# A wait for the first batch's exponentials ahead of GpSimd's second batch of gathers, in a four-layer graph network

## The chip, the cores and the metric

The kernel runs on one core of a Trainium2 chip. The metric is the device time of one execution in microseconds (us), lower being better. The profile is one execution of the same program, taken by the hardware profiler. The engines are named as in the profile: PE is TensorE, PEld its weight loads, DVE is VectorE, ACT is ScalarE, POOL is GpSimd and SP is SyncE. Each engine works through its own instructions in order and waits on semaphores for the others.

## The reference

Four graph layers are added to a residual `x` of 3750 nodes by 256 features. Each is fed with a normalised, rectified copy of `x`. The graph has 63750 edges, sorted by destination. The layer that the change touches is the first, graph attention with 8 relation types and 4 heads:

```python
feat_all = jnp.einsum('ni,rhid->rnhd', inputs, conv_weights)
feat_src_e = feat_all[edge_type, edge_src]
feat_dst_e = feat_all[edge_type, edge_dst]
el = jnp.sum(feat_src_e * attn_l[edge_type], axis=-1)
er = jnp.sum(feat_dst_e * attn_r[edge_type], axis=-1)
e = jax.nn.leaky_relu(el + er, negative_slope=LEAKY_SLOPE)
m = jax.ops.segment_max(e, edge_dst, num_segments=N_NODES)
ex = jnp.exp(e - m[edge_dst])
denom = jax.ops.segment_sum(ex, edge_dst, num_segments=N_NODES)
alpha = ex / denom[edge_dst]
h = jax.ops.segment_sum(alpha[..., None] * feat_src_e, edge_dst, num_segments=N_NODES)
```

The layers behind it are a graph convolution with a cluster softmax, a message layer with an edge network and a three-layer perceptron, and a mean over neighbours.

## The kernel before

The edges are cut into T = 500 tiles of 128, and the tiles into NS = 25 batches of NB = 20. A table of all node features under all relation types (`feat_d`) is written to memory first. The attention stage then runs batch by batch, and four engines share it:

- POOL runs `gather_feat`: one indirect DMA for each tile t fetches the 128 source rows of that tile (256 features and 4 attention terms each) from `feat_d` into `RING`, a buffer of three batches. The semaphore `rows_in[b % 3]` counts what has landed of batch b. From tile 60 on, a gather waits until the sum of the tile 60 places earlier is done, since it takes that tile's place in the ring. Behind the gathers POOL waits for the zeroing of the adjacency matrix `a_d` and then issues 499 scatters into it, each of them held back by the sums too (`agg_ps`).
- DVE runs the softmax of a batch in four pieces, `soft_in`, `soft_local`, `soft_rows` and `soft_shift`. `soft_in(b)` waits for all 20 gathers of batch b. For batch 0 the four run one after the other ahead of the loop. In the loop over batch b DVE adds each tile's product into `SUMS`, and the pieces for batch b + 1 are set between the adds, ahead of tiles 0, 4, 7 and 10.
- ACT takes the exponentials (`soft_exp`), copies them, turned by PE, into `EXT` (`soft_take`), which adds 1 to the semaphore `ex_sb`, and scales the gathered rows of the batch, 80 pieces of 64 columns (line 576). The exponentials of batch b + 1 stand in its queue ahead of the scaling of tile 14 of batch b, the copy behind tile 18.
- PE turns small matrices for the softmax and runs `gat_sum(b, k)`: seven matrix products that sum a tile's scaled rows by destination. It writes one of four PSUM banks, so it can be four tiles ahead of DVE's adds (`added`).

Since `soft_in(b + 1)` is what DVE does first in the loop over batch b, these two lines set the order around the change:

```python
SOFT_DVE = {0: soft_in, 4: soft_local, 7: soft_rows, 10: soft_shift}
dve.wait_ge(rows_in[b % 3], 16 * NB * (b // 3 + 1))
```

The first gather waits until the whole table has been written. SP zeroes `a_d` a piece at a time, each piece after 15 more sums, and later loads the edge attributes, also behind the sums. The edge network, the scatters and all layers behind them follow from there.

Of the kernel before, what the change touches and what calls it, by code (L numbers as in the profile page):

```python
# [46 lines left out]
def gnn(nc, x, src, dst, edge_attr, edge_type, conv_w, attn_l, attn_r, h_bias, gcn_w, gcn_b, cluster,  # L47
# [23 lines left out]
    NB = 20  # L71
# [15 lines left out]
    with ExitStack() as ctx:  # L87
# [3 lines left out]
        def sem(name):  # L91
            return ctx.enter_context(nc.semaphore(name))
# [153 lines left out]
        def s(name):  # L246
            if name not in S:
                S[name] = sem(name)
            return S[name]
# [210 lines left out]
        @block.gpsimd  # L460
        def _(pool):
            step = Steps(pool, s("pool_steps"))
            step(pool.memset(IDENT[:, :], 0.0))
            pool.affine_select(out=IDENT[:, :], in_=IDENT[:, :], compare_op=ALU.not_equal, fill=1.0, base=0,
                               pattern=[[-1, P]], channel_multiplier=1).then_inc(s("const_ready"), 1)
            pool.iota(IOTA[:, :], pattern=[[1, P]], base=0, channel_multiplier=0,
                      allow_small_or_imprecise_dtypes=True).then_inc(s("const_ready"), 1)
            pool.iota(IOTP[:, :], pattern=[[P, 2]], base=0, channel_multiplier=1,
                      allow_small_or_imprecise_dtypes=True).then_inc(s("const_ready"), 1)

            def gather_feat(table):

                for t in range(T):
                    if t >= 3 * NB:
                        pool.wait_ge(s("agg_ps"), t - 3 * NB + 1 + 20)
                    pool.indirect_dma_start(  # L476
                        RING[:, t // NB % 3, t % NB, :], None, table,
                        bass.IndirectOffsetOnAxis(ap=IDXST[:, t:t + 1], axis=0),
                    ).then_inc(rows_in[t // NB % 3], 16)

            pool.wait_ge(s("n0_tp"), NT)
            step(pool.memset(SEL, 0.0))
            step(pool.affine_select(out=SEL[:, 0, :], in_=SEL[:, 0, :], compare_op=ALU.not_equal, fill=1.0, base=NB,
                                    pattern=[[-NB, P]], channel_multiplier=1))
            for c in range(2):
                v = SEL[:, 1 + c, :].rearrange("p (h n) -> p h n", h=2)
                step(pool.affine_select(out=v, in_=v, compare_op=ALU.not_equal, fill=1.0, base=-2 * NB * c,
                                        pattern=[[-NB, 2], [0, DH]], channel_multiplier=1))
            pool.memset(EXT, 1.0).then_inc(s("sel_ready"), 1)
            pool.wait_ge(s("dve_mark"), DVE_MARKS["er_all"])  # L490
            step(pool.iota(TCOL, pattern=[[1, T]], base=0, channel_multiplier=0, allow_small_or_imprecise_dtypes=True))
            pool.memset(ZRO, 0.0).then_inc(s("zero_ready"), 1)
            pool.wait_ge(s("idx_ready"), 2)
            for i in range(2):
                pool.wait_ge(s(f"stage_out{i}"), 16 * NJ)
            gather_feat(feat_d.rearrange("n (r d) -> (n r) d", r=R))

            pool.wait_ge(s("a_zero"), 16 * NT)
            for t in range(TR):
                if t % MOST == 0:  # L500
                    pool.wait_ge(s("dve_mark"), DVE_MARKS["adj_ready" if t else "adj_most"])
                if t < BESIDE_GAT:
                    pool.wait_ge(s("agg_ps"), 20 + T - BESIDE_GAT + t)
                else:
                    pool.wait_ge(s("agg_ps"), 20 + T + t - BESIDE_GAT)
                pool.indirect_dma_start(  # L506
                    a_d.rearrange("n (w o) -> (n w) o", o=1), bass.IndirectOffsetOnAxis(ap=IDXS[:, t:t + 1], axis=0),
                    VAL[:, t:t + 1], None,
                ).then_inc(a_set[t % 4], 16)
            pool.wait_ge(s("l3_d"), 7 * (NJ - 1) + 1)  # L510
            pool.memset(SG, 0.0).then_inc(s("acc_zero"), 1)  # L511
# [1360 lines left out]
```

## Time and profile before

| | us |
|---|---|
| median of 3 executions | 3461.85 |
| fastest, slowest of them | 3460.49, 3472.3 |
| profiled execution, its time | 3469.55 |
| profiled execution, its span from the first to the last instruction | 3467.7 |

The granted TensorE clock is 0.936 of full speed in the mean over the span. The span is what the rows below are taken from. Times in a row count from the span's start, so a row at 445.19 us lies 445.19 us behind the first instruction.

### The profile page before, as it was taken

To read this page: it belongs to the slowest core of one execution; us is meant where nothing else is said; L and a number is where in the kernel's file an instruction comes from. 1 tells how busy PE (TensorE), PEld (TensorE's weight loads), DVE (VectorE), ACT (ScalarE), POOL (GpSimd) and SP (SyncE) were. 2 spreads that over 40 slices of the span, in tenths; PEclk is the share of its full clock that TensorE was granted. 3 is DMA by queue.
4 is the path that set the end of the run, shared out by engine and by line. 5 is a ranking of instruction groups with operands and counts; after the bars stand their busy time and mean duration, and the time that the engine had idled before them with its cause. 6 is when DMAs were issued, how large, how long until landed. Compare 5 with 4: busy or idle time off the path is not lost.

```text
span 3467.7 us, 51054 instructions
## 1 busy us (share of the span) xinstructions
PE 3036.1 (88%) x15920; PEld 1905.8 (55%) x15984; DVE 1974.8 (57%) x5774; ACT 1222.0 (35%) x3509; POOL 997.3 (29%) x1015
## 2 busy tenths in 40 slices
PE   2999668888888999999627899989999999999998
PEld 2554335555555799999502444445555555545545
DVE  6576658888888777665301543335555555522334
ACT  1222247666676544443200310014444444410000
POOL 0000277766664777777730000000000000000000
PEclk6899879999999999999768699999999999999999
DMA  5354445544452111111038233330000000022232
GB/s 119 104 173 168 148 132 159 159 150 146 147 161 78 24 33 35 33 30 30 12 121 291 65 115 101 104 105 6 5 5 6 6 5 5 23 81 78 77 103 78
DMA packets 232496, 296.61 MB, mean 86 GB/s; under 512 B 120614, under 2 KB 156891, under 8 KB 228187
## 3 DMA queue, kind: packets, MB, share of 16 engines
q1 hardware_dynamic: 187995, 195.19, 18.8%
q0 software_dynamic: 39968, 66.75, 7.4%
q10 hardware_dynamic: 4320, 31.95, 2.3%
q8 instruction: 118, 1.93, 0.2%
q14 instruction: 95, 0.78, 0.1%
HBM read 220.38 MB, written 73.40 MB: 85 GB/s over the span
## 4 chain that ended last, share of the span: by engine, by line
PE 61%; DVE 18%; issue 7%; DMA 4%; POOL 3%; ACT 3%; DVEq 3%; SPq 0%
PE PS L1096 15%; PE PS L926 14%; PE PS L912 6%; PE PS L899 6%; PE PS L807 5%; PE PS L758 4%; DMA BG<-a_d 3%; DVE SUMS L1477 3%; PE PS L876 3%; DVE SUMS L1475 2%; DVE OHB L1441 2%; DVE BG L1622 2%; DVEq L1491 2%; POOL a_d L506 2%; POOL BG L476 1%
## 5 line engine op out<-in xcount | busy, mean ns | idle before, releaser
L506 POOL DMA_INDIRECT a_d<-VAL,IDXS x499 | 500.5, 1003 | 182.2 <-issue 114.3
L1096 PE MATMUL PS<-BG,SL 128*128 128x512 f32 (+1 forms) x1440 | 538.4, 530 | 12.1 <-ACT SL L672 12.1
L476 POOL DMA_INDIRECT BG<-feat_d,IDXST x500 | 485.3, 971 | 194.4 <-issue 109.5
L576 ACT ACTIVATE BG<-BG,SL 128x64 f32<-128x64 f32 x2000 | 482.0, 335 | 0.0
L1096 PEld LDWEIGHTS PS<-BG,SL 128*128 128x128 f32 x1440 | 276.6, 195 | 251.5 <-issue 222.4
L511 POOL MEMSET BG<- 128x7680 f32 x1 | 6.5, 6499 | 1293.6 <-DVE MV L1754 1293.6
L876 PE MATMUL PS<-OHB,BG 128*128 128x128 f32 x2000 | 370.6, 310 | 0.0
L876 PEld LDWEIGHTS PS<-OHB,BG 128*128 128x128 f32 x2000 | 272.2, 197 | 116.1 <-issue 116.1
L1475 DVE TENSOR_TENSOR SUMS<-SUMS,PS 128x384 f32 x500 | 275.8, 552 | 62.5 <-PE PS L758 45.7
L912 PE MATMUL PS<-OHB,AL 128*128 128x128 f32 x2000 | 296.2, 276 | 3.8 <-ACT AL L594 2.4
L1559 DVE TENSOR_TENSOR SUMS<-SUMS,PS 128x256 f32 x500 | 209.8, 420 | 145.3 <-PE PS L912 140.5
L912 PEld LDWEIGHTS PS<-OHB,AL 128*128 128x128 f32 x2000 | 279.1, 192 | 17.4 <-DVE OHB L1447 3.2
L899 PE MATMUL PS<-W1A,BG 65*128 65x256 f32 x1000 | 259.0, 381 | 0.0
L874 PE MATMUL PS<-OHB,SL 128*5 128x128 f32 x1000 | 197.2, 280 | 64.4 <-ACT BG L576 43.8
L807 PE MATMUL PS<-SUMS,BG 128*128 128x512 f32 x480 | 232.7, 614 | 4.9 <-DVEq L1333 4.9
L758 PE MATMUL PS<-IDENT,SUMS 128*128 128x128 f32 (+4 forms) x736 | 173.7, 272 | 71.4 <-DVE SUMS L1401 40.6
L659 ACT ACTIVATE SM<-SM,EPSC 128x1 f32<-128x1 f32 x60 | 17.7, 294 | 539.7 <-DVE SM L1715 539.7
L926 PE MATMUL PS<-AL,BG 128*128 128x512 bf16 (+1 forms) x906 | 192.9, 369 | 4.8 <-DVE SUMS L1678 3.0
L926 PE MATMUL PS<-AL,SUMS 128*128 128x512 bf16 (+1 forms) x893 | 188.5, 365 | 5.6 <-DVE X L1826 3.2
L672 ACT ACTIVATE SL<-PS,COL 128x128 f32<-128x128 f32 x480 | 173.7, 475 | 25.9 <-PE PS L758 25.9
L899 PEld LDWEIGHTS PS<-W1A,BG 65*128 65x128 f32 x1000 | 171.2, 191 | 13.9
L1033 PE MATMUL PS<-BG 128*30 128x512 bf16 (+1 forms) x270 | 81.1, 390 | 109.6 <-DMA BG<-a_d 103.8
(276 smaller groups left out, 4228.3 us busy)
## 6 DMA issues: line engine op xcount, KB each, us to landing
BG<-a_d SPq DMA_DIRECT2D x171, 256.0 KB, 4.3
AL<-a_d SPq DMA_DIRECT2D x137, 256.0 KB, 2.6
a_d<-SUMS SPq DMA_DIRECT2D x30, 1088.0 KB, 5.2
feat_d<-SUMS ACTq DMA_DIRECT2D x30, 1040.0 KB, 4.9
BG<-rel_d SPq DMA_DIRECT2D x100, 160.0 KB, 3.1
BG<-in_edge_attr_dram SPq DMA_DIRECT2D x124, 128.0 KB
SUMS<-a_d SPq DMA_DIRECT2D x52, 256.0 KB, 2.6
BG<-feat_d,IDXST POOLq DMA_INDIRECT x500, 2.8
```

Source lines behind the costliest of these rows:

```text
L476: pool.indirect_dma_start(RING[:, t // NB % 3, t % NB, :], None, table, bass.IndirectOffsetOnAxis(ap=IDXST[:, t:t + 1], axis=0),).then_inc ...
L506: pool.indirect_dma_start(a_d.rearrange("n (w o) -> (n w) o", o=1), bass.IndirectOffsetOnAxis(ap=IDXS[:, t:t + 1], axis=0), VAL[:, t:t + 1 ...
L576: last = act.activation(v, v, ACT.Copy, scale=EXT[:, b % 2, k, 1 + q:2 + q])
L758: return pe.transpose(out_ap, in_ap, IDENT[0:k, 0:k])
L807: last = pe.matmul(PS[:, 4 + q, :], HT[:, c, t * P:(t + 1) * P], WALL[:, c, q * 512:(q + 1) * 512], start=(c == 0), stop=(c == 1))
L876: last = pe.matmul(PS[:, bank, (c + 1) * P:(c + 2) * P], RING[:, b % 3, k, c * P:(c + 1) * P], OH[:, k % 10, :], start=True, stop=True)
L899: last = pe.matmul(PS[:, 4 + q, k * D:(k + 1) * D], EAT[v % 2][:, 2 * q + k, :], W1A[:, :], start=True, stop=True)
L912: last = pe.matmul(PS[:, AGG_BANKS[k], c * P:(c + 1) * P], HM[v % 2][:, k, c * P:(c + 1) * P], OH[:, 4 * (v % 2) + k, :], start=True, stop ...
L926: last = pe.matmul(PS[:, 4 * (g % 2) + 2 * c + o // 512, 0:m], lhs(t, part)[:, c * P:(c + 1) * P], rhs[:, o:o + m], start=(t == 0 and part ...
L1096: last = pe.matmul(PS[:, to + q, 0:width], lhs[:, i, c, :], w[:, c, q * width:(q + 1) * width], start=(c == 0), stop=(c == kc - 1))
L1475: add = tt(a, a, PS[:, AGG_BANKS[n % 4], 0:3 * P].rearrange("p (a n) -> p a n", a=3), ALU.add)
L1559: add = tt(a, a, PS[:, AGG_BANKS[k], 0:D].rearrange("p (a n) -> p a n", a=2), ALU.add)
```

## The change

POOL waits once more: ahead of tile 20, the first of the second batch, it waits until `ex_sb` is 1, which is when ACT has copied the exponentials of batch 0 into `EXT`. The two lines added shift the later lines of the file by two.

```diff
             def gather_feat(table):
 
                 for t in range(T):
+                    if t == NB:
+                        pool.wait_ge(s("ex_sb"), 1)
                     if t >= 3 * NB:
                         pool.wait_ge(s("agg_ps"), t - 3 * NB + 1 + 20)
                     pool.indirect_dma_start(
```

On POOL, from the last constants of the set-up to the first scatters, this stood before (x59 is a run of like instructions; what an instruction waits for stands in brackets):

```order
L491 IOTA SUMS 128x500 [waits dve_mark]
L492 MEMSET SUMS 128x2176 [waits pool_steps]
L476 DMA BG<-feat_d,IDXST 128x260 [waits stage_out1,stage_out0,idx_ready]
L476 DMA BG<-feat_d,IDXST 128x260 x59
L476 DMA BG<-feat_d,IDXST 128x260 [waits agg_ps] x440
L506 DMA a_d<-VAL,IDXS 16711680x1 [waits agg_ps,dve_mark,a_zero]
```

And this stands in the same place of POOL's queue now:

```order
L493 IOTA SUMS 128x500 [waits dve_mark]
L494 MEMSET SUMS 128x2176 [waits pool_steps]
L478 DMA BG<-feat_d,IDXST 128x260 [waits stage_out1,stage_out0,idx_ready]
L478 DMA BG<-feat_d,IDXST 128x260 x19
L478 DMA BG<-feat_d,IDXST 128x260 [waits ex_sb]
L478 DMA BG<-feat_d,IDXST 128x260 x39
L478 DMA BG<-feat_d,IDXST 128x260 [waits agg_ps] x440
L508 DMA a_d<-VAL,IDXS 16711680x1 [waits agg_ps,dve_mark,a_zero]
```

The run of 59 gathers behind the first is cut in two: 19 go out as before, the 20th behind the first waits for `ex_sb`, and 39 more stand behind it. No instruction changes its place, and the other engines' queues are the same.

## Rows read from the trace of the kernel before

**Rows 1.** The page, part 4: the chain that ended last, by engine.

```profile
PE 61%; DVE 18%; issue 7%; DMA 4%; POOL 3%; ACT 3%; DVEq 3%; SPq 0%
```

**Rows 2.** The chain of waits, 400 to 560 us: start, length, what.

```profile
442.32 0.94 POOL BG L476
443.57 0.95 POOL BG L476
...
467.36 2.78 DMA BG<-feat_d,IDXST
471.75 0.36 DVE SUMS L1477 x2
```

**Rows 3.** Timeline of DVE: start, length, line, operation, idle time before and its end.

```profile
445.19 0.30 DVE L1399 TENSOR_TENSOR SUMS<-BG,AL 128x80 f32<-128x80 f32 x1 [16.71 <-DMA BG<-feat_d,IDXST]
...
450.85 0.29 DVE L1436 TENSOR_TENSOR SUMS<-PS,SUMS 80x128 f32<-80x128 f32 x1
...
470.24 0.29 DVE L1399 TENSOR_TENSOR SUMS<-BG,AL 128x80 f32<-128x80 f32 x1 [16.80 <-DMA BG<-feat_d,IDXST]
...
497.19 0.30 DVE L1399 TENSOR_TENSOR SUMS<-BG,AL 128x80 f32<-128x80 f32 x1
```

**Rows 4.** Waits, 445 to 1112 us: who for whom, total, times, longest.

```profile
DVE SUMS L1399 <- DMA BG<-feat_d,IDXST: 33.5, 2, 16.8
```

**Rows 5.** Timeline of ACT, batches 0 and 1.

```profile
455.07 0.32 ACT L563 ACTIVATE SL<-PS 128x80 f32<-128x80 f32 x1 [2.24 <-PE PS L862]
455.42 13.46 ACT L576 ACTIVATE BG<-BG,SL 128x64 f32<-128x64 f32 x56
485.42 0.31 ACT L559 ACTIVATE SUMS<-SUMS 80x129 f32<-80x129 f32 x1 [16.54 <-DVE SUMS L1436]
```

**Rows 6.** Timeline of PE around 1081 us: the sum behind a late gather.

```profile
1081.20 0.42 PE L758 MATMUL PS<-IDENT,SUMS 128*128 128x128 f32 x1
```

**Rows 7.** Timeline of POOL: a gather that waited, and the first scatter.

```profile
1081.90 0.94 POOL L476 DMA_INDIRECT BG<-feat_d,IDXST  x1 [2.83 <-PE PS L758]
...
1113.07 0.99 POOL L506 DMA_INDIRECT a_d<-VAL,IDXS  x1 [25.83 <-PE PS L758]
```

**Rows 8.** Timeline of POOL: last gather of batch 2, first of batch 3.

```profile
492.37 0.95 POOL L476 DMA_INDIRECT BG<-feat_d,IDXST  x1 [0.30 <-issue]
493.62 0.95 POOL L476 DMA_INDIRECT BG<-feat_d,IDXST  x1 [0.30 <-issue]
```

**Rows 9.** Timeline of PE in batch 0: products of single tiles, one pause.

```profile
457.20 1.22 PE L876 MATMUL PS<-OHB,BG 128*128 128x128 f32 x4
...
470.87 0.43 PE L758 MATMUL PS<-IDENT,SUMS 128*80 128x128 f32 x1 [7.25 <-DVE SUMS L1401]
...
472.76 1.22 PE L876 MATMUL PS<-OHB,BG 128*128 128x128 f32 x4
...
476.46 0.71 PE L876 MATMUL PS<-OHB,BG 128*128 128x128 f32 x4
```

**Rows 10.** Window: bounds, length, PE, PEld, DVE, ACT, POOL, clock, DMA, GB/s.

```profile
456.60:462.30 5.70, 5.61 (x21) 3.41 (x21) 0.00 (x0) 5.70 (x25) 4.23 (x5) 0.50 0.40 110
```

**Rows 11.** Timeline of POOL and DVE around 415 us: POOL's row.

```profile
415.11 7.88 POOL L476 DMA_INDIRECT BG<-feat_d,IDXST  x1 [0.30 <-issue]
```

**Rows 12.** The same stretch, DVE's row.

```profile
414.01 8.16 DVE L1378 TENSOR_TENSOR X<-X,SL 128x7680 f32<-128x7680 f32 x1
```

**Rows 13.** Timeline of DVE, 1085 to 1112 us: softmax of batch 23.

```profile
1088.64 0.29 DVE L1399 TENSOR_TENSOR SUMS<-BG,AL 128x80 f32<-128x80 f32 x1
...
1103.09 0.29 DVE L1436 TENSOR_TENSOR SUMS<-PS,SUMS 80x128 f32<-80x128 f32 x1
```

**Rows 14.** Windows from one batch's exponentials to the next, columns as above.

```profile
485.40:512.20 26.80, 23.13 (x154) 14.98 (x154) 24.05 (x83) 19.52 (x82) 20.33 (x22) 1.00 0.61 192
...
907.00:937.00 30.00, 26.10 (x154) 17.21 (x154) 24.05 (x83) 19.60 (x83) 19.04 (x21) 0.89 0.52 164
...
1103.40:1130.50 27.10, 23.13 (x154) 14.98 (x154) 24.01 (x83) 19.55 (x83) 12.85 (x14) 1.00 0.01 1
```

## The prediction

> **What bounds the kernel now.** I read the chain of waits first. On it PE holds most of the span and POOL 3% [rows 1], so a change to POOL's gathers matters only where they are on that 3%. The chain of the attention stage's start shows where: it runs through the gathers, one behind the other, from the first of batch 0 to the last of batch 1, then through that gather's landing, and goes to DVE and PE from there [rows 2]. DVE's timeline and its waits say the same from the other side. DVE starts the softmax of batch 0 at 445.19 when its gathers have landed, is through with it at 451.14, and starts that of batch 1 at 470.24 after 16.80 us of idle time; these two are all its waits for gathers, 33.5 us [rows 3, 4]. Batch 2's softmax, at 497.19, waits for none. So in this kernel POOL is the bound up to 470.24 and has a lead behind it.
>
> **What the change adds.** One wait on POOL, ahead of tile 20, and no work on any engine. The wait ends when ACT's copy ends, at 455.07 + 0.32 = 455.39 [rows 5]. Before, tile 20 was issued at 443.57 [rows 2], so the wait isn't met on arrival: at 1.25 us a gather (443.57 to 467.36 are 19 steps) ten of the batch were already out by then.
>
> POOL wakes a little after the copy. The nearest row is a late gather that waited for PE: the sum ended at 1081.20 + 0.42 = 1081.62 and the gather began at 1081.90, 0.28 us later [rows 6, 7]. I take 0.28; the ends are 0 and 0.6, twice that row, since the waker here is ACT. Tile 20 thus starts at 455.67, which is 12.10 us later than before.
>
> The chain behind it: 19 steps of 1.25 us and a landing of 2.78 us, as before [rows 2], since the same instructions run with the same queue behind them. That puts the softmax of batch 1 at 470.24 + 12.10 = 482.34. What was hidden before, the 10.20 us from 445.19 to 455.39 that DVE, PE and ACT need for batch 0, lay beside POOL's gathers; now it stands in a row with them. The rest of the 12.10, less than 2 us, is the landing of batch 0 and the wake.
>
> **Who waits behind it.** On POOL all later gathers and the scatters stand behind the wait. DVE meets the missing batch as the first thing in its loop, so all adds of batch 0 stand behind it. PE can go four tiles ahead of the adds and then stops, as it did before, when it stood 7.25 us [rows 9]. ACT had scaled 14 tiles (56 pieces) from 455.42 on and then stood 16.54 us for the softmax of batch 1 [rows 5]; its stand grows by the same 12.10. Nobody among them can work ahead to make it up: what could be done early was done early before.
>
> **Where the next stall would come.** Batch 2's last gather started at 492.37 and, with the same landing, was there at 495.15; DVE wanted it at 497.19 [rows 3, 8]. The margin is 2.04 us. Both ends move by 12.10, so it stays. Batch 3's first gather, at 493.62, needs the sum of tile 0, whose products ended near 458.4 [rows 9]. Behind that the attention stage, the zeroing, the scatters (the first at 1113.07, after 25.83 us of waiting [rows 7]) and the later layers all follow from the sums, so the delay goes to the end undiminished.
>
> **PE's clock.** The first tiles of batch 0 ran at half clock (granted 0.50, the level of 1.2 GHz), 1.22 us for the four products of a tile [rows 9, 10]. After the pause of 7.25 us the products are at 1.22 again, and at 0.71 two tiles on. A pause of some 19 us therefore meets a clock that is at the lower level already, and the restart costs what it did. The bound is one more slow tile: its four products cost 1.22 - 0.71 = 0.51 more, all seven by the same measure 0.9. I take 0. The Trainium skill, "TensorE: Matmul & The Clock Gate", Part 1, knows two levels only, with idleness leading to the lower; the trace agrees in its 1.22 before and after the pause.
>
> **A rule that speaks for the change.** First the rows. POOL and DVE do hold each other up here: a gather that began at 415.11 took 7.88 us, beside a DVE addition with both inputs in SBUF that ran 8.16 us from 414.01 [rows 11, 12], while the later ones take 0.95 [rows 8]. If it worked the other way too, batch 0's softmax would gain from POOL's silence. The rows of DVE speak against that: its first operation took 0.30 us at 445.19, with POOL's second gather of batch 1 in progress (443.57 + 1.25 = 444.82, and 0.95 long), and 0.29 us at 1088.64, when POOL stood still (from 1087.24 to 1113.07); the last one took 0.29 both times [rows 3, 7, 13]. So the gain is 0. The Trainium skill, "SBUF — State Buffer", section "SBUF: two separate sides", says that the pair of ports shared by the two engines is locked for a whole instruction by whichever comes first, for a DVE operation with two SBUF inputs only against a GpSimd operation that reads SBUF. By that, each of the seven such operations in the softmax could have stood behind a gather; the rows show none that did.
>
> **The sum.** 455.39 + 0.28 - 443.57 = +12.10 us, from +11.8 (no wake) to +13.3 (wake 0.6 and a slow tile). Against the profiled execution, 3469.55, this gives 3481.7; against the median of the three others, 3461.85, it gives 3474.0. The four executions before lie from 3460.49 to 3472.3 with a mean of 3466.0, so the shown median stands at their low end, and 3466.0 + 12.1 = 3478.1. I forecast between the last two: **3476 us**, 0.4% above the median. About 0.5%, 17.3 us here, is what a measurement of this kernel tells from no change, so this is a loss that may just not be told.
>
> **Rivals.**
> 1. *The slow batches fall otherwise, and it ends slower by more than 0.5%.* From one batch's exponentials to the next the stage takes between 26.5 and 30.0 us; there are 23 such stretches (the first, the longest and the last are shown), 12 with the clock at 1.00 all through (mean 26.9) and 11 with it between 0.88 and 0.94 (mean 29.3) [rows 14]. The place is PE's pause ahead of tile 14. Which batches fall slow may be drawn anew when the stage starts 12 us later; a batch more costs 2.4 us. From 3476, two more pass 3479.2 (3461.85 + 17.3); four more give 3485.6. For it: the executions before differ by 12 us. Against: it can as well go the other way, three fewer giving 3469.
> 2. *The delay is taken up behind.* Then the time is 3462 to 3466. For it: POOL has a lead later on. Against: rows 2 and 4 have DVE waiting for exactly these gathers, and I find nothing downstream with a start of its own.
> 3. *The softmax of batch 0 gets faster without the gathers* (the rule on the port). Seven operations of DVE with up to 0.95 us each, 6.7 in all, would leave +5.4: 3461.85 + 5.4 = 3467.3, or 3471 by the mean. Against: the equal durations above. Even all of the 10.20 us gained would leave about +2, so the change can't come out faster in this way.
> 4. *The wait does nothing.* That is excluded by 443.57 against 455.39.
>
> **How the numbers follow.** The shift of about 12 with the usual scatter: 0.65. Rival 1: 0.20. Rival 2: 0.07. Rival 3: 0.08. The range reaches from 3464 (rival 3 in most of its width, half of rival 2) to 3487 (four to five more slow batches); the likeliest case alone spans 3470 to 3482. Slower by over 0.5%: all of rival 1 and the upper tenth of the likeliest, 0.27. Faster by over 0.5% would take more than 29 us back, only the clock could do that, 0.02. Within 0.5%: 0.71.
>
> **What would show it.** In the changed kernel's trace the first gather of batch 1 should start at 455.7, not 443.6, with about 12 us of idle time released by ACT's copy; DVE's softmax of batch 1 at about 482.3 with 29 us of idle time ahead, that of batch 2 at about 509.3 without a wait for a gather; the first scatter and the end some 12 us later. The chain of waits should go from batch 0's landing over DVE, PE and ACT to POOL. I would be wrong if batch 0's softmax took clearly less than 10.2 us, if batch 2 waited for its gathers, or if the later batches changed their lengths by more than the clock explains.

## The result, and the profile after

The changed kernel takes 3475.82 us in the median of 18 executions (3469.35 to 3490.98), the kernel before 3462.89 in the median of 18 of its own beside them (3454.32 to 3473.24). The ratio is 1.0044 with a 95% interval of 1.0031 to 1.0057, which is a loss of 15.2 us (10.7 to 19.7) on 3463; the two medians themselves differ by 12.9 us. That is the sign that was forecast, and the time lies in the range. The loss is 0.44%, below the 0.5% named there, though its interval reaches 0.57%. The profiled execution of the changed kernel took 3479.7 us, with a span of 3477.9.

The page's part 4 of the changed kernel, the chain by engine, is nearly that of [rows 1]; ACT now stands ahead of POOL.

```profile
PE 61%; DVE 18%; issue 7%; DMA 4%; ACT 3%; POOL 3%; DVEq 3%; SPq 0%; ACTq 0%
```

The chain of waits at the start of the attention stage answers to [rows 2] (start, length, what). There the gathers followed each other without a break, 442.32 to 443.57. Here the last gather of batch 0 lands, and the whole softmax of batch 0 stands on the chain before the next gather (`...` marks rows left out):

```profile
442.21 2.75 DMA BG<-feat_d,IDXST
445.05 0.30 DVE SUMS L1401
...
451.07 1.28 ACT L561
...
454.92 0.33 ACT SL L565
455.50 0.94 POOL BG L478
...
479.23 2.79 DMA BG<-feat_d,IDXST
482.11 0.31 DVE SUMS L1401
```

POOL's timeline has the pause itself ahead of the first gather of batch 1, then the last gather of batch 2 and the first scatter:

```profile
455.50 0.94 POOL L478 DMA_INDIRECT BG<-feat_d,IDXST  x1 [12.35 <-ACT SL L565]
...
504.21 0.94 POOL L478 DMA_INDIRECT BG<-feat_d,IDXST  x1 [0.30 <-issue]
...
1121.62 0.99 POOL L508 DMA_INDIRECT a_d<-VAL,IDXS  x1 [25.83 <-PE PS L760]
```

ACT's timeline has the copy that ends the pause. It also shows that the row of 1.28 us in the chain above is the loading of ACT's function table, which lay beside the gathers before and is paid now:

```profile
451.07 1.28 ACT L561 ACT_TABLE_LOAD   x1 [28.18 <-DVE SUMS L1438]
...
454.92 0.32 ACT L565 ACTIVATE SL<-PS 128x80 f32<-128x80 f32 x1 [2.24 <-PE PS L864]
...
497.36 0.31 ACT L561 ACTIVATE SUMS<-SUMS 80x129 f32<-80x129 f32 x1 [28.62 <-DVE SUMS L1438]
```

DVE's timeline answers to [rows 3], with the first operation of the softmax of batches 0, 1 and 2 and the last one of batch 0:

```profile
445.05 0.29 DVE L1401 TENSOR_TENSOR SUMS<-BG,AL 128x80 f32<-128x80 f32 x1 [16.64 <-DMA BG<-feat_d,IDXST]
...
450.71 0.29 DVE L1438 TENSOR_TENSOR SUMS<-PS,SUMS 80x128 f32<-80x128 f32 x1
...
482.11 0.30 DVE L1401 TENSOR_TENSOR SUMS<-BG,AL 128x80 f32<-128x80 f32 x1 [28.82 <-DMA BG<-feat_d,IDXST]
...
510.63 0.30 DVE L1401 TENSOR_TENSOR SUMS<-BG,AL 128x80 f32<-128x80 f32 x1
```

The table of waits answers to [rows 4]: still two waits of DVE for gathers, and one of them 12.0 us longer.

```profile
DVE SUMS L1401 <- DMA BG<-feat_d,IDXST: 45.5, 2, 28.8
```

From the softmax of batch 0 to that of batch 1 it was 470.24 - 445.19 = 25.05 us before and is 482.11 - 445.05 = 37.06 now. I use this distance below, since it is free of what happens before and behind it.

### The profile page after: what moved, and what is told of

It is laid out like the page before. It is cut to its first block, busy times and chain, and to the rows that moved or that the text cites. A ratio compares the mean times of both kernels' runs of the same rounds, so it can differ in the third digit from the quotient of the medians.

```text
span 3477.9 us, 51054 instructions
## 1 busy us (share of the span) xinstructions
PE 3038.0 (87%) x15920; PEld 1907.9 (55%) x15984; DVE 1974.2 (57%) x5774; ACT 1222.0 (35%) x3509; POOL 997.2 (29%) x1015
## 4 chain that ended last, share of the span: by engine, by line
PE 61%; DVE 18%; issue 7%; DMA 4%; ACT 3%; POOL 3%; DVEq 3%; SPq 0%; ACTq 0%
PE PS L1098 15%; PE PS L928 14%; PE PS L914 6%; PE PS L901 6%; PE PS L760 4%; PE PS L809 4%; DVE SUMS L1479 3%; DMA BG<-a_d 3%; PE PS L878 3%; DVE SUMS L1477 2%; DVE OHB L1443 2%; DVE BG L1624 2%; DVEq L1493 2%; POOL a_d L508 2%; POOL BG L478 1%
```

## The experiments

Theory: up to batch 1 the gathers, one behind the other, are the path, so whatever holds them up there is paid one for one; behind that they have a lead. Rivals: a pause costs a fixed price, since it draws the clock's slow batches anew; any pause of the gathers is paid; or it is hidden once DVE has work.

**The pause five tiles later.**

```diff
-                    if t == NB:
+                    if t == NB + 5:
                         pool.wait_ge(s("ex_sb"), 1)
```

> The same wait on the first exponentials, but ahead of tile 25 and not of tile 20. Theory (the wait's length is put into the chain of gathers one for one): tile 25 went out at 449.87 us in the kernel before and would go out near 455.6 now, 5.8 us later, so the time is 3463 + 5.8 = 3469 us, a ratio of 1.0017, and the softmax of batch 1 starts near 476.0 us. Rival (a pause there costs a fixed price, because it draws the clock's slow batches anew): as much as the change itself, 3476 to 3478 us.

Measured: 3470.82 us, ratio 1.0024 (1.0005 to 1.0044), 8 us. DVE's timeline, softmax of batches 0 and 1:

```profile
447.40 0.29 DVE L1401 TENSOR_TENSOR SUMS<-BG,AL 128x80 f32<-128x80 f32 x1 [16.71 <-DMA BG<-feat_d,IDXST]
478.25 0.29 DVE L1401 TENSOR_TENSOR SUMS<-BG,AL 128x80 f32<-128x80 f32 x1 [22.61 <-DMA BG<-feat_d,IDXST]
```

The distance is 478.25 - 447.40 = 30.85 us, 5.80 more than before, which is the theory's 5.8. The time has 5.8 us in its interval and doesn't rule out the rival's 13 (1.0038).

**A longer pause.**

```diff
-                        pool.wait_ge(s("ex_sb"), 1)
+                        pool.wait_ge(s("msg_ready"), 10)
```

> The wait ahead of tile 20 is made longer: it is on the tenth scaled tile of batch 0 (ACT reaches it near 465.1 us) in place of the first exponentials (455.4 us). Theory (one for one): tile 20 goes out near 465.3 us, 21.8 us later than in the kernel before, the softmax of batch 1 starts near 492.0 us, and the time is 3463 + 21.8 = 3485 us, a ratio of 1.0063. Rival (fixed price): 3476 to 3478 us. Rival (part of a longer wait is taken up behind): between the two.

Measured: 3485.24 us, ratio 1.0056 (1.0036 to 1.0077), 19.4 us. POOL and DVE in their timelines, first gather of batch 1 and softmax of batches 0 and 1:

```profile
463.57 0.94 POOL L478 DMA_INDIRECT BG<-feat_d,IDXST  x1 [22.04 <-ACT BG L578]
```

```profile
443.44 0.29 DVE L1401 TENSOR_TENSOR SUMS<-BG,AL 128x80 f32<-128x80 f32 x1 [16.68 <-DMA BG<-feat_d,IDXST]
490.26 0.30 DVE L1401 TENSOR_TENSOR SUMS<-BG,AL 128x80 f32<-128x80 f32 x1 [38.58 <-DMA BG<-feat_d,IDXST]
```

The distance is 46.82 us, 21.77 more than before. So DVE's start follows the pause one for one here too. By this run's time alone a fixed price of 13 us stays in the interval (1.0038). Set beside the run before, which was measured in the same series, it falls: the executions with the longer pause are 9.6 us slower in the mean (3.7 to 15.0, an estimate by resampling the executions) and 14.4 in the median, where a fixed price gives none. One for one gives 16.0, at the upper edge, so by the times the size stays rough.

**A pause in the middle of the stage.**

```diff
+                    if t == 240:
+                        pool.wait_ge(s("agg_ps"), t - 3 * NB + 1 + 20 + 10)
```

> A pause of about the same length as that of the change, but in the middle of the stage: ahead of tile 240 POOL waits for a sum that lies 10 tiles further on than the one it would need, about 10 x 1.35 = 13.5 us. Theory (gathers are on the path only up to batch 1 and have a lead of some 20 tiles afterwards): no change, 3463 us, ratio 1.000, and no wait of DVE for gathers in the middle of the stage. Rival (any pause of the gathers of this length is paid): +13.5 us, 3476 us, ratio 1.004.

Measured: 3466.42 us, ratio 1.0003 (0.9988 to 1.0019). POOL's timeline and the waits of DVE:

```profile
734.34 0.94 POOL L478 DMA_INDIRECT BG<-feat_d,IDXST  x1 [13.70 <-PE PS L760]
```

```profile
DVE SUMS L1401 <- DMA BG<-feat_d,IDXST: 33.5, 2, 16.9
```

POOL stood 13.70 us, longer than in the change, and DVE's waits for gathers are those of the kernel before, 33.5 us in two. It costs nothing that shows, and 13.5 us (1.0039) is excluded. So a pause of POOL isn't paid as such; its place decides.

**DVE's long addition out of POOL's way.** The forecast rests on the gathers being the path at the start. Then shortening them must pay too.

```diff
-            step(tt(X[:, :, :], X[:, :, :], bc(HB.unsqueeze(1), [P, NT, D]), ALU.add))
 ...
             def attention_out(t):
 
+                step(tt(X[:, t, :], X[:, t, :], HB, ALU.add))
```

> No pause. In the kernel before, DVE's addition of the bias to all of X (8.16 us, both inputs in SBUF) runs beside the fourth gather, which takes 7.88 us in place of 0.95. Here that addition is taken away from the start and done tile by tile, 30 additions of 256 columns, when a tile's attention output is added in the edge network's stage. Theory (the first 40 gathers are the path, and DVE's long addition holds POOL up): the fourth gather takes about 1 us, the softmax of batch 0 starts near 438.3 us and that of batch 1 near 463.3 us, and the time is 3463 - 6.9 = 3456 us, ratio 0.998. Rival (DVE's additions delay the edge network's stage, 30 x 0.3 = 9 us): 3463 to 3465 us, no gain. Rival (the gather was long for another reason): the softmax of batch 0 stays at 445.2 us.

Measured: 3454.83 us, ratio 0.9965 (0.9946 to 0.9984), 12 us faster (5.5 to 18.7, which holds the 6.9 expected). POOL's timeline, the first gather and the fourth, which was [rows 11], and DVE's, softmax of batches 0 and 1:

```profile
405.94 1.12 POOL L476 DMA_INDIRECT BG<-feat_d,IDXST  x1 [0.47 <-issue]
...
413.01 0.95 POOL L476 DMA_INDIRECT BG<-feat_d,IDXST  x1 [0.30 <-issue]
```

```profile
436.45 0.29 DVE L1398 TENSOR_TENSOR SUMS<-BG,AL 128x80 f32<-128x80 f32 x1 [16.70 <-DMA BG<-feat_d,IDXST]
461.46 0.29 DVE L1398 TENSOR_TENSOR SUMS<-BG,AL 128x80 f32<-128x80 f32 x1 [16.78 <-DMA BG<-feat_d,IDXST]
```

The softmax of batch 0 starts at 436.45, 30.51 us behind the first gather (405.94) in place of 445.19 - 407.90 = 37.29 in the kernel before, so 6.78 us came back, and 6.9 were expected. The distance to batch 1 is 461.46 - 436.45 = 25.01, as before. The 30 additions in the edge network's stage, 0.42 us each, cost nothing that shows, so the first rival falls, and with the gather's 0.95 the second.

**The same addition in short pieces, at its old place.**

```diff
-            step(tt(X[:, :, :], X[:, :, :], bc(HB.unsqueeze(1), [P, NT, D]), ALU.add))
+            for t in range(NT):
+                step(tt(X[:, t, :], X[:, t, :], HB, ALU.add))
```

> No pause. The bias is added to X at the same place as in the kernel before, but in 30 additions of 256 columns (about 0.42 us each) in place of one of 7680. Theory (POOL is held up only while one DVE instruction runs, so short ones let it in between): no gather of batch 0 takes more than about 1.5 us behind the second, the softmax of batch 0 starts 4 to 6 us earlier against the first gather than in the kernel before (37.3 us behind it there), and the time is 5 us less, ratio 0.9985. Rival (what counts is DVE's work in all): gathers are slow by 8 us in sum, the distance stays 37.3 us, ratio 1.000 or more.

Measured: 3462.84 us, ratio 0.9987 (0.9968 to 1.0006). The timelines of POOL and of DVE:

```profile
410.15 4.47 POOL L476 DMA_INDIRECT BG<-feat_d,IDXST  x1 [1.02 <-DMA feat_d<-SUMS]
...
416.67 1.06 POOL L476 DMA_INDIRECT BG<-feat_d,IDXST  x1 [0.30 <-issue]
418.03 1.07 POOL L476 DMA_INDIRECT BG<-feat_d,IDXST  x1 [0.31 <-issue]
```

```profile
415.56 13.73 DVE L1379 TENSOR_TENSOR X<-X,SL 128x256 f32<-128x256 f32 x30
...
442.32 0.29 DVE L1400 TENSOR_TENSOR SUMS<-BG,AL 128x80 f32<-128x80 f32 x1 [6.72 <-DMA BG<-feat_d,IDXST]
```

Beside 13.73 us of additions, more than the 8.16 in one piece, a gather takes 1.07 us and not 7.88. The softmax of batch 0 starts at 442.32, 32.17 us behind the first gather (410.15), 5.12 less than before. The comparison isn't quite alike: here the first gather met DVE's other long instruction (4.47 us), in the kernel before the second, and the third gather starts 6.52 us behind the first in place of 5.47. So it is the length of one DVE instruction that holds POOL up, not DVE's work in all. The time doesn't show it: its interval holds both the 5 us and no change.

**DVE adds ten tiles ahead of batch 1's softmax, with the change.**

```diff
+            SOFT_DVE_0 = {10: soft_in, 11: soft_local, 12: soft_rows, 13: soft_shift}
+            SOFT_PE_0 = {12: soft_turn, 13: soft_ends, 14: soft_carry, 16: soft_back}
```

These two tables are used in the loop over batch 0 alone, the old ones in all others.

> The change, and in the loop over batch 0 the four pieces of batch 1's softmax stand ahead of tiles 10 to 13 and not of tiles 0, 4, 7 and 10, so that DVE can add ten tiles (8.6 us) while batch 1's gathers are on their way. The forecast said that nobody can work ahead. Theory (the order of DVE's queue forbids it, and behind it batch 2's gathers are the next stall): DVE's wait for batch 1 shrinks from 28.8 to about 20 us, but its softmax of batch 2 then waits for gathers, 24.9 us behind that of batch 1 in place of 28.5; 3.5 us come back, the time is 1.0030 to 1.0034 of the kernel before. Rival (the pause is hidden once DVE has work): the whole 8.6 us come back, ratio 1.0015 to 1.002. Rival (DVE's order is of no account): 1.0044.

Measured: 3482.48 us, ratio 1.0046 (1.0028 to 1.0064). DVE's timeline, softmax of batches 1 and 2:

```profile
481.16 0.29 DVE L1403 TENSOR_TENSOR SUMS<-BG,AL 128x80 f32<-128x80 f32 x1 [10.29 <-DMA BG<-feat_d,IDXST]
...
506.16 0.30 DVE L1403 TENSOR_TENSOR SUMS<-BG,AL 128x80 f32<-128x80 f32 x1 [2.10 <-DMA BG<-feat_d,IDXST]
```

The idle time ahead of batch 1 falls to 10.29 us, further than expected, but DVE isn't at work in all of the difference: it waits 5.41 us for PE's first tile, and the ten adds take from 457.76 to 470.88, the second and third behind waits for PE of about 1 us each. Batch 2 waits for its gathers now, 25.00 us behind batch 1, where the changed kernel had 510.63 - 482.11 = 28.52. So 3.5 us are back there, as the theory has it. In the time they don't show; the interval holds 1.0034 and 1.0044 alike and excludes that all 8.6 came back (1.002). So the first rival falls, the time is inconclusive between theory and the second rival, and the trace speaks for the theory.

**Both long instructions of DVE short.** The fourth experiment's kernel with one more edit:

```diff
-            step(tt(CONT[:, :, 1:P], D80[:, :, 1:P], D80[:, :, 0:P - 1], ALU.is_equal))
+            for b in range(0, NS, 5):
+                step(tt(CONT[:, b:b + 5, 1:P], D80[:, b:b + 5, 1:P], D80[:, b:b + 5, 0:P - 1], ALU.is_equal))
```

> No pause, the bias added in the edge network's stage as in the run before, and DVE's comparison of neighbouring destinations (3.46 us, both inputs in SBUF, beside the second gather, which takes 3.7 us) cut into five of about 0.7 us. Theory: the second gather falls by 2 us or more, the softmax of batch 0 starts about 2.5 us earlier against the first gather than with the bias moved alone (30.5 us behind it there), and the time is 9 us less than that of the kernel before, ratio 0.997 (0.9965 with the bias moved alone, interval 0.9946 to 0.9984, so the two may not be told apart by the time). Rival (the gather waits for the sum of the pieces): no difference, 30.5 us.

Measured: 3458.88 us, ratio 0.9968 (0.9952 to 0.9984). POOL's timeline, the first, second and fourth gather, and DVE's, the operation behind the five pieces and the softmax of batch 0:

```profile
406.47 1.12 POOL L476 DMA_INDIRECT BG<-feat_d,IDXST  x1 [0.51 <-issue]
407.90 1.44 POOL L476 DMA_INDIRECT BG<-feat_d,IDXST  x1 [0.30 <-issue]
...
411.34 1.58 POOL L476 DMA_INDIRECT BG<-feat_d,IDXST  x1 [0.30 <-issue]
```

```profile
411.10 1.00 DVE L1374 TENSOR_SCALAR SL<-SL 80x3225 bf16<-80x3225 bf16 x1
...
435.19 0.29 DVE L1399 TENSOR_TENSOR SUMS<-BG,AL 128x80 f32<-128x80 f32 x1 [14.18 <-DMA BG<-feat_d,IDXST]
```

The second gather takes 1.44 us (3.61 with the bias moved alone), the softmax of batch 0 starts 435.19 - 406.47 = 28.72 us behind the first gather. That is 1.8 us better than 30.51, less than the 2.5 expected: the fourth gather became longer, 1.58 against 0.95. It began just behind the start of DVE's operation of 1.00 us, which has a single SBUF input and is still one instruction. In the time the two kernels can't be told apart. Either is faster than both kernels of this study, by 0.3% to 0.4% against the kernel before.

**The change on top of the moved addition.** The fourth experiment's kernel with the two lines of the change:

```diff
+                    if t == NB:
+                        pool.wait_ge(s("ex_sb"), 1)
```

> The change on top of the kernel whose bias is added later. Theory (the pause puts the 10.2 us of batch 0's softmax, its landing and the wake in a row with the gathers, wherever batch 0 lands): the distance from the softmax of batch 0 to that of batch 1 is 37.0 us, 12.0 more than without the pause; the time is 0.9965 + 0.0035 = 1.000 of the kernel before. Rival (with batch 0 earlier DVE has the pause hidden): 0.9965.

Measured: 3471.22 us, ratio 1.0014 (0.9994 to 1.0033). DVE's timeline, softmax of batches 0 and 1:

```profile
439.26 0.29 DVE L1400 TENSOR_TENSOR SUMS<-BG,AL 128x80 f32<-128x80 f32 x1 [16.68 <-DMA BG<-feat_d,IDXST]
476.35 0.29 DVE L1400 TENSOR_TENSOR SUMS<-BG,AL 128x80 f32<-128x80 f32 x1 [28.84 <-DMA BG<-feat_d,IDXST]
```

The distance is 476.35 - 439.26 = 37.09 us, 12.08 more than the 25.01 without the pause: the price of the pause is the same with batch 0 earlier. The time, 0.9965 without and 1.0014 with it, lost 0.49%. The two ratios come from two series, and their difference is uncertain by about 0.27%, so the 0.35% expected is inside. The rival's 0.9965 is excluded.

The pauses together, with DVE's start of batch 1 against that of batch 0. The pause in the middle of the stage comes only after both, so its distance is that of the kernel before by its place and says nothing of its price; there DVE's waits and the time decide.

| pause | distance, us | longer by | time, % | interval, % |
|---|---|---|---|---|
| none (kernel before) | 25.05 | | | |
| middle of the stage, 13.70 us | 25.10 | (pause comes later) | +0.03 | -0.12 to +0.19 |
| ahead of tile 25 | 30.85 | 5.80 | +0.24 | +0.05 to +0.44 |
| the change | 37.06 | 12.01 | +0.44 | +0.31 to +0.57 |
| to the tenth scaled tile | 46.82 | 21.77 | +0.56 | +0.36 to +0.77 |

One for one would be 0.17%, 0.35% and 0.63% for the last three, and each lies in its interval. A fixed 0.38% would lie in all three as well; what speaks against it is the second run set beside the first.

## Why the prediction was right

- **The wake.** 0.28 us was taken from a wait for PE. ACT's copy ended at 454.92 + 0.32 = 455.24 and POOL began at 455.50, 0.26 us later. The pause is 12.35 us between two gathers, 12.05 more than the usual 0.30. So tile 20 went out 12.05 us later than it would have without the wait, where the sum had 12.10.
- **The chain behind it.** 12.10 us were forecast, the distance grew by 12.01. The chain of waits runs as foretold, from batch 0's landing over DVE, PE and ACT to POOL.
- **No gain from POOL's silence (rival 3).** From the first operation of batch 0's softmax to the end of ACT's copy it took 10.20 us before, with gathers beside it, and takes 455.24 - 445.05 = 10.19 without them. The rule of the Trainium skill, "SBUF — State Buffer", section "SBUF: two separate sides", holds here in one direction: DVE's long instruction with two SBUF inputs, which came first, holds up the gather, which reads its indices (`IDXST`) from SBUF. DVE's row ends at 422.17 and the gather's at 422.99 (7.88 us long, against 1.07 beside short ones), as its lock for a whole instruction would have it. That a gather holds up DVE, no run here shows: DVE's pieces of the bias addition took 0.42 us each beside gathers and in the edge network's stage. Of the two operations that the prediction timed beside gathers only the first has both inputs in SBUF, so the 10.20 and 10.19 us are the stronger reading.
- **The margin of batch 2.** No wait came of it, as forecast: DVE's waits for gathers are still two. But the margin didn't stay, it grew from 2.04 to 3.6 us. The last gather of batch 2 started at 504.21, 11.84 later, and with a landing of 2.79 was there at 507.00; DVE came at 510.63, 13.44 later and not 12.10, since batch 1's softmax to batch 2's took 28.52 us in place of 26.95. The granted clock in that stretch was 0.83 (482.1 to 510.6), and 0.89 before (470.2 to 497.2). That it would be the next stall was shown when DVE was given work ahead: 2.10 us of waiting for batch 2.
- **PE's clock behind the longer pause.** The four products of the first tiles behind it took 1.23, 1.22 and then 0.71 us, as in [rows 9]; the slow tile that was the upper bound didn't come. The rows of the prediction leave out one that its reading needs. Ahead of the pause of 7.25 us the fourth tile of batch 0 had been fast already, so it was in the pause that the clock fell (granted 0.86 from 462.3 to 463.6, and 0.50, the level of 1.2 GHz, from 471 to 476). A longer pause had nothing more to lose. First that tile in the kernel before, then the tiles behind the pause in the changed one:

```profile
462.79 0.71 PE L876 MATMUL PS<-OHB,BG 128*128 128x128 f32 x4
```

```profile
484.64 1.23 PE L878 MATMUL PS<-OHB,BG 128*128 128x128 f32 x4
...
488.42 0.71 PE L878 MATMUL PS<-OHB,BG 128*128 128x128 f32 x4
```

- **Nobody can work ahead.** This sentence was too strong. It holds for DVE's queue as written. With the queue reordered DVE added ten tiles in its wait, and 3.5 us came back ahead of the next stall.
- **The delay goes to the end undiminished.** The times bear this out within their interval. In the one pair of profiles the delay wanders: 11.94 us at batch 1's exponentials (497.36 against [rows 5]), 8.55 at the first scatter (1121.62 against [rows 7]), 10.2 at the end of the span. Between the exponentials of batch 1 and those of batch 24 the kernel before takes 645.05 us and the changed one 641.65.
- **Rival 1, the slow batches.** Its mechanism is real, but nothing shows it to be what the change costs. The same 23 stretches, with 3542 PE instructions each time, were compared in all profiles that have batch 1's softmax at its old place. With a pause ahead of one of batch 1's gathers they took 629.56, 638.51, 641.65 and 648.52 us, without one 641.58, 645.05, 645.31, 652.49 and 656.05. The two groups overlap, and nine profiles don't settle whether they differ; what leaning there is goes the other way than this rival has it. The windows of the two extremes (bounds, length, busy times, granted clock, DMA, GB/s), first the moved addition with the pause, then both instructions short:

```profile
492.20:1121.76 629.56, 543.66 (x3542) 351.86 (x3542) 548.79 (x1888) 449.53 (x1886) 435.93 (x460) 0.98 0.49 147
```

```profile
475.11:1131.16 656.05, 570.30 (x3542) 370.09 (x3542) 549.67 (x1888) 450.45 (x1887) 437.14 (x461) 0.93 0.47 141
```

PE is busy 26.6 us longer for 3542 instructions in both, at a mean granted clock of 0.93 against 0.98, and the stretch is 26.5 us longer. The busy times of DVE, ACT and POOL are the same within 1.3 us. Of the executions' spread of 22 us in the changed kernel this is the likely source. The granted clock on record for each execution goes with it: the fastest (3469.35 us) has a mean of 0.938, the three slowest (3490.12 to 3490.98) have 0.930, and over all 20 on record the correlation of time and clock is -0.96. Which batches were slow in them is not shown, as they have no traces.

The 15.2 us by the ratio and the 12.9 between the medians both have the trace's 12.0 within the uncertainty (10.7 to 19.7), so a further loss of some us is neither shown nor excluded. That the forecast of 3476 met the median of 3475.82 so closely is in part luck: it was set between two figures 4 us apart, from four executions of the kernel before, and the executions of the changed kernel lie up to 22 us apart. What the prediction had right beyond luck is the 12.10 us and where they come from.

## What to carry to other kernels

A wait on an engine that has a lead in most of a stage is still paid in full where that lead isn't built up yet: here the first two batches. Read which transfer a stage's start waits for, and count what the wait puts in a row that lay side by side; then look at what else delays these transfers, since taking that away pays in the same way (here a long vector instruction beside the gathers: 6.78 us). When a single profile is compared with another, compare a distance inside one stage, as a clock that changes from batch to batch can move the end by more than the change does.

## What the hardware showed beyond expectation

- A DVE instruction with both inputs in SBUF stretched a gather to nearly its own length when long (8.16 us: 7.88; 3.46 us, with one of 1.00 right behind it: 3.74), and by 0.12 us when 0.42 us long, though these ran one behind the other for 13.73 us.
- Both inputs in SBUF are not needed for it: beside DVE's operation of 1.00 us on bf16 with one SBUF input a gather took 1.58 us in place of 0.95. It ended 0.82 us behind that operation, as the gather of 7.88 us did behind the long addition. That was seen, and not tested by itself.
- The granted TensorE clock over one and the same stretch of 3542 instructions was between 0.93 and 0.98 in the profiles, which is 26.5 us of 656.
